# Gaussian splat and wavelet kernel: one exponent table per axis, and four of the eighteen kernel remainders and products on other engines

### What does this kernel compute?

```python
kernel = exp(-0.5 * (xx2 / sx2 + yy2 / sy2)); kernel = kernel / kernel.max()
# shift along one axis, then along the other
gx = gat_w(x0) * (1 - fx) + gat_w(x0 + 1) * fx
kt = gat_h(y0) * (1 - fy) + gat_h(y0 + 1) * fy
out = einsum('bpc,phw->bchw', colors * opacity, kt)
x = x + splat(group_norm(x))              # the first half
x = x + wavelet_convolution(group_norm(x))
```

### Which lines change?

- The constants hold one table of exponents per axis, a ratio of the two bilinear weights per pixel and axis, and one table of the product of the larger-side weights. The four weight tables are gone. An exponent of -1e34 takes the place of the masks. The table that the core loads shrinks from 985 to 449 columns of f32.
- The profiles are made by DVE in one instruction per block (table + ratio * next), in place of three POOL instructions for the columns and eight of DVE for the rows. The opacity is no longer multiplied into the column profile; it enters with the products.
- DVE makes product 0 and products 4 to 17; POOL makes 1, 2 and 3. Products 0 to 3, and remainders 0 and 1, stand ahead of `normalise(0)` on POOL, and roundings 0 and 1 stand between ACT's two passes of statistics.
- DVE subtracts remainders 14 and 17; POOL subtracts the other sixteen.
- `normalise(0)` has one small POOL instruction fewer ahead of the pixels; DVE's and POOL's part of the pixels use (x - mean) * scale and no bias.
- The spread tables are made by POOL. PE turns two groups of tile 0 before its first splat, not three; the order of roundings and turns in the first tile is changed.

```diff
+            pool.wait_ge(prod_rows, 1)
+            pool.wait_ge(gx_done, 1)
+            kernel(1)
+            kernel(2)
+            kernel_lo(0)
+            kernel(3)
+            kernel_lo(1)
             normalise(0)
-            for n in range(CH):
-                kernel_lo(n)
+            for n in range(2, CH):
+                if n not in VECTOR_LO:
+                    kernel_lo(n)
...
+                kernel_hi(0)
+                kernel_hi(1)
                 act.wait_ge(first_step, 2)
                 act.activation(waste0, xs, ACT.Square, bias=first_negm,
                                accum_out=first_stats[:, 2:3]).then_inc(first_sq, 1)
...
-                link(pool.tensor_tensor(rstd, var, mhalf, ALU.pow))
-                pool.tensor_scalar(scale, rstd, XS, None, ALU.mult)
-                pool.tensor_scalar(bias, mean, rstd, -XS, ALU.mult, ALU.mult).then_inc(scale1, 1)
+                pool.tensor_tensor(scale, var, mhalf, ALU.pow).then_inc(scale1, 1)
                 pool.wait_ge(scale1, q + 1)
+                pool.tensor_scalar(bias, mean, scale, -1.0, ALU.mult, ALU.mult).then_inc(bias1, 1)
...
+            for j in range(NJ):
+                ins = dve.scalar_tensor_tensor(gx[:, j], ex[:, j, :, 1:NCW + 1], ratio_x[:, j:j + 1],
+                                               ex[:, j, :, 0:NCW], ALU.mult, ALU.add)
+            ins.then_inc(gx_done, 1)
+            dve.wait_ge(gx_done, 1)
+            kernel(0)
...
-            for n in range(CH):
+            for n in range(POOL_PRODUCTS, CH):
                 kernel(n)
...
+                if n - 2 in VECTOR_LO:
+                    kernel_lo(n - 2)
                 for t, m in LO_AFTER.get(n, []):
                     pixels_lo(t, [m])
+            kernel_lo(CH - 1)
```

More of the change, by code:

```diff
@@ L65 @@
 KOFF = [sum(SIZES[:n]) for n in range(CH + 1)]
+NEVER = -1e34
 def profile_tables(blocks, width, start, pixel):
     first = (PATCH - K) // 2
-    arg = np.zeros((P, blocks, width + 1), np.float32)
-    w0 = np.zeros((P, blocks, width), np.float32)
-    w1 = np.zeros((P, blocks, width), np.float32)
+    arg = np.full((P, blocks, width + 1), NEVER, np.float32)
+    part = np.zeros((P, blocks), np.float64)
     for p in range(P):
         for k in range(blocks):
+            part[p, k] = shift(pixel(p, k)) - np.floor(shift(pixel(p, k)))
             for h in range(width + 1):
-                y = start[k] + h + shift(pixel(p, k))
-                n = int(np.floor(y)) - first
+                n = int(np.floor(start[k] + h + shift(pixel(p, k)))) - first
                 if 0 <= n < K:
                     arg[p, k, h] = -0.5 * (-5.0 + 10.0 * n / (K - 1)) ** 2
[L81 to L84, removed]
+    return arg.reshape(P, -1), part
 EDGE_HI, EDGE_LO = 0, 32
@@ L112, in constants @@
                 inverse[np.arange(C), s, dc, dr, np.arange(C)] = 0.5 * sign
+    argy, party = profile_tables(NA, NRW, [r[0] for r in ROWS], lambda p, a: RB * a + p // CB)
+    argx, partx = profile_tables(NJ, NCW, [c[0] for c in COLS], lambda p, j: CB * j + p % CB)
+    both = ((1 - partx)[:, :, None] * (1 - party)[:, None, :]).reshape(P, CH)
     parts = [np.eye(P, dtype=np.float32)]
-    parts += profile_tables(NA, NRW, [r[0] for r in ROWS], lambda p, a: RB * a + p // CB)
-    parts += profile_tables(NJ, NCW, [c[0] for c in COLS], lambda p, j: CB * j + p % CB)
-    parts += [(-2.0 / PIX * (k == 0)).astype(np.float32)[:, None], np.full((P, 1), -0.5, np.float32)]
+    parts += [(-2.0 / PIX * (k == 0))[:, None], np.full((P, 1), -0.5), np.full((P, 1), GN_EPS / XS ** 2)]
+    parts += [argy, argx, party / (1 - party), partx / (1 - partx), both]
     parts += [inverse.reshape(P, P), edge_table()]
-    return np.ascontiguousarray(np.concatenate(parts, axis=1))
-CONST_W = P + NA * (3 * NRW + 1) + NJ * (3 * NCW + 1) + 2
+    return np.ascontiguousarray(np.concatenate([t.astype(np.float32) for t in parts], axis=1))
+TABLES = P + 3
+CONST_W = TABLES + NA * (NRW + 1) + NJ * (NCW + 1) + NA + NJ + CH
+LATER = GR * PATCH + 2 * P + 1 + EDGE_W
+POOL_PRODUCTS = 4
 def splat_wavelet_kernel(nc, const, x, sigma_x, sigma_y, opacity, dw_w, dw_b, pw_w, pw_b, cv_w, cv_b, out):
@@ L134, in splat_wavelet_kernel @@
         x_sb = sb("x_sb", [P, PAIRS, H // 2 * W])
-        cst = sb("cst", [P, CONST_W])
+        cst = sb("cst", [P, TABLES + LATER])
+        pool_rows = sb("pool_rows", [P, POOL_PRODUCTS, NRW])
         kt = sb("kt", [P, 2, KOFF[-1]], F16)
@@ L182, in splat_wavelet_kernel @@
         ex = prof[:, EY:EY + EX].rearrange("p (j a w) -> p j a w", j=NJ, a=NA)
-        PT = EY + EX
-        ty = prof[:, PT:PT + CH * NRW].rearrange("p (j a h) -> p j a h", j=NJ, a=NA)
-        tx = prof[:, PT + CH * NRW:PT + CH * (NRW + NCW)].rearrange("p (j a w) -> p j a w", j=NJ, a=NA)
         gprof = r_sb[:, 1, :]
@@ L196, in splat_wavelet_kernel @@
         ident = cst[:, 0:P]
[L197 to L206, removed]
+        mean_ll, mhalf, eps_scaled = (cst[:, P + n:P + n + 1] for n in range(3))
+        at = TABLES
+        argy = cst[:, at:at + NA * (NRW + 1)].rearrange("p (a h) -> p a h", a=NA)
+        at += NA * (NRW + 1)
+        argx = cst[:, at:at + NJ * (NCW + 1)].rearrange("p (j w) -> p j w", j=NJ)
+        at += NJ * (NCW + 1)
+        ratio_y, ratio_x, both_parts = cst[:, at:at + NA], cst[:, at + NA:at + NA + NJ], cst[:, at + NA + NJ:CONST_W]
+        waste = cst[:, TABLES:TABLES + GR * PATCH]
+        AROW = TABLES + GR * PATCH
         arow, pws = cst[:, AROW:AROW + P], cst[:, AROW + P:AROW + 2 * P + 1]
         edge_in = cst[:, AROW + 2 * P + 1:AROW + 2 * P + 1 + EDGE_W]
-        assert AROW + 2 * P + 1 + EDGE_W <= at
-        mean_ll, mhalf = (cst[:, at + n:at + n + 1] for n in range(2))
+        assert AROW >= CONST_W
         low = x_sb[0:2 * C, 0, 0:SP].rearrange("p (h w) -> p h w", w=W)
@@ L220, in splat_wavelet_kernel @@
         bank_splat, bank_tr = banks[0:NG], banks[NG:8]
-        ey = psum[:, 2 * 512:2 * 512 + EY].rearrange("p (j a h) -> p j a h", j=NJ, a=NA)
-        gy = psum[:, 4 * 512:4 * 512 + CH * NRW].rearrange("p (j a h) -> p j a h", j=NJ, a=NA)
+        ey = prof[:, 0:EY].rearrange("p (j a h) -> p j a h", j=NJ, a=NA)
         bank_out = banks[0:2]
@@ L246, in splat_wavelet_kernel @@
         ey_done, ex_done = sem("ey_done"), sem("ex_done")
-        opn_done, gx_done = sem("opn_done"), sem("gx_done")
+        gx_done = sem("gx_done")
         omax_done, omax_row = sem("omax_done"), sem("omax_row")
@@ L250, in splat_wavelet_kernel @@
         first_count, first_step, first_sq = sem("first_count"), sem("first_step"), sem("first_sq")
-        var1, scale1, xh_pool, xh_act = sem("var1"), sem("scale1"), sem("xh_pool"), sem("xh_act")
+        var1, scale1, bias1 = sem("var1"), sem("scale1"), sem("bias1")
+        xh_pool, xh_act = sem("xh_pool"), sem("xh_act")
         xh_dve = sem("xh_dve")
-        prod_done, kt_hi_done, kt_lo_done = sem("prod_done"), sem("kt_hi_done"), sem("kt_lo_done")
+        prod_done, prod_pool, prod_rows = sem("prod_done"), sem("prod_pool"), sem("prod_rows")
+        kt_hi_done, kt_lo_done, kt_lo_dve = sem("kt_hi_done"), sem("kt_lo_done"), sem("kt_lo_dve")
         tr_done, xt_hi_done, xt_lo_done = sem("tr_done"), sem("xt_hi_done"), sem("xt_lo_done")
@@ L294, in groups_of @@
             return [g for g, (r0, r1) in enumerate(SPLAT_GROUPS) if max(r0, w0) < min(r1, w1)]
-        FIRST_TURNS = {1: 3, 4: 4}
-        NEXT_TURNS = [{5: 0, 6: 1, 7: 2, 10: 3, 11: 4}, {12: 0, 13: 1, 14: 2, 16: 3, 17: 4},
+        FIRST_TURNS = {0: 2, 2: 3, 4: 4}
+        NEXT_TURNS = [{7: 0, 8: 1, 10: 2, 12: 3, 14: 4}, {12: 0, 13: 1, 14: 2, 16: 3, 17: 4},
                       {3: 0, 4: 1, 5: 2, 7: 3, 8: 4}, {}]
@@ L301, in splat_wavelet_kernel @@
         EXCHANGE, MOMENTS, MOMENTS_IN = (1, 6), (2, 9), (0, 3)
[L303 to L307, removed]
+        HI_AFTER = {5: [(0, 2)], 7: [(0, 3)], 8: [(0, 4)], 9: [(1, 0)], 10: [(1, 1)], 11: [(1, 2)],
+                    13: [(1, 3)], 15: [(1, 4)]}
+        LO_AFTER = {4: [(0, 0), (0, 1)], 6: [(0, 2)], 8: [(0, 3)], 10: [(0, 4)], 11: [(1, 0)], 12: [(1, 1)],
+                    13: [(1, 2)], 15: [(1, 3)], 17: [(1, 4)]}
+        RIGHT_AFTER = 7
         POOL_RESULTS = 2
+        VECTOR_LO = (14, 17)
         LOWER_TURN = NJ * HALF // RB // 4
@@ L481, in _ @@
             sp.dma_start(cvb[:, :], cv_b.rearrange("(o a) -> o a", a=1)).then_inc(w_in, 16)
-            sp.wait_ge(gx_done, 1)
             sp.dma_start(edge_in, const[:, CONST_W + P:CONST_W + P + EDGE_W]).then_inc(edge_row, 16)
@@ L520, in normalise @@
             def normalise(q):
-                rstd, scale, bias = (gn1[:, 8 * q + n:8 * q + n + 1] for n in range(3))
+                scale, bias = (gn1[:, 8 * q + n:8 * q + n + 1] for n in (1, 2))
                 mean, var, negm = (gn1[:, 8 * q + n:8 * q + n + 1] for n in (3, 4, 7))
                 pool.wait_ge(var1, q + 1)
-                link(pool.tensor_tensor(rstd, var, mhalf, ALU.pow))
```

(103 more changed lines are left out.)

### Where does the old version spend its time?

How to read it: one execution, slowest core, us unless ns; L and a number is a source line. 1 busy time by engine, 2 the same in 40 slices (tenths; PEclk the granted TensorE clock), 3 DMA queues, 4 the chain that set the end, 5 groups by cost and what they waited for, 6 DMA issues and landing times.

```text
span 237.8 us, 3442 instructions
## 1 busy us (share of the span) xinstructions
PE 200.6 (84%) x1329; PEld 127.2 (54%) x1329; DVE 185.5 (78%) x233; ACT 120.2 (51%) x230; POOL 123.7 (52%) x82
## 2 busy tenths in 40 slices
PE   0105888889999999999899989899639999999991
PEld 0004667568888988878444544344314445544450
DVE  1787978997299849999699997599969999028084
ACT  2436997521977649032799635722165425332231
POOL 0758999932900081000059964689980699951000
PEclk9999999999999999999999999999967999999998
DMA  7999600000024260000000899996329662296917
GB/s 192 225 237 214 129 3 0 0 3 11 4 86 126 45 154 3 0 3 0 0 1 3 176 182 214 192 212 149 82 47 223 157 123 50 52 236 155 224 32 199
DMA packets 12037, 24.62 MB, mean 104 GB/s; under 512 B 5603, under 2 KB 6645, under 8 KB 10997
## 3 DMA queue, kind: packets, MB, share of 16 engines
q1 hardware_dynamic: 8756, 19.48, 36.9%
q10 hardware_dynamic: 3264, 4.93, 9.1%
HBM read 6.11 MB, written 4.72 MB: 46 GB/s over the span
## 4 chain that ended last, share of the span: by engine, by line
PE 40%; POOL 18%; issue 16%; DVE 12%; DMA 5%; ACT 5%; SPq 2%; DVEq 0%; ACTq 0%; POOLq 0%
PE psum L1000 23%; PE psum L931 13%; DVE psum L1162 9%; POOL kt L538 7%; DMA x_sb<-in_x_dram 4%; PE psum L896 3%; POOL r_sb L373 2%; POOL r_sb L374 2%; DMA ht<-hp 2%; POOL hp L381 2%; POOL hp L382 2%; SPq L427 1%; ACT kt L759 1%; POOL xh_t L565 1%; DVE small L1038 1%
## 5 line engine op out<-in xcount | busy, mean ns | idle before, releaser
L1000 PE MATMUL psum<-xt_u,cv_t 128*128 128x480 f16 (+1 forms) x540 | 107.4, 362 | 9.0 <-ACT kt L759 7.1
L1000 PEld LDWEIGHTS psum<-xt_u,cv_t 128*128 128x128 f16 x540 | 53.2, 99 | 62.6 <-issue 12.8
L931 PE MATMUL psum<-kt,xt_u 128*128 128x280 f16 (+14 forms) x648 | 76.2, 274 | 3.3 <-POOL kt L538 3.2
L1162 DVE SCALAR_TENSOR_TENSOR psum<-xh_t,dwc,psum 128x768 f32<-128x768 f32 (+1 forms) x36 | 64.7, 1821 | 6.8 <-ACT psum L731 6.1
L931 PEld LDWEIGHTS psum<-kt,xt_u 128*128 128x128 f16 x648 | 58.8, 99 | 18.5 <-POOL kt L538 3.6
L759 ACT ACTIVATE kt<-psum,small 128x10 f32<-128x10 f32 (+7 forms) x84 | 30.1, 447 | 37.9 <-PE psum L1000 37.9
L691 ACT ACTIVATE r_sb<-psum,small 128x480 f32<-128x480 f32 (+1 forms) x20 | 12.0, 636 | 27.4 <-PE psum L931 27.4
L1162 DVE SCALAR_TENSOR_TENSOR acc<-xh_t,dwc,acc 128x768 f32<-128x768 f32 (+1 forms) x12 | 21.7, 1836 | 3.2 <-ACT acc L731 2.9
L373 POOL TENSOR_TENSOR r_sb<-x_sb 128x1152 f32<-128x1152 f32 x2 | 5.3, 2638 | 31.9 <-DVE x_sb L1083 31.9
L584 POOL TENSOR_TENSOR hp<-kt 128x1152 f32<-128x1152 f32 x3 | 9.0, 3015 | 14.3 <-DMA kt<-kt 14.3
L742 ACT ACTIVATE xt_u<-psum 128x768 f16<-128x768 f32 x9 | 7.3, 811 | 17.8 <-DVE psum L1162 17.6
(11 more groups left out here) (133 smaller groups left out, 211.4 us busy)
## 6 DMA issues: line engine op xcount, KB each, us to landing
ht<-hp SPq DMA_DIRECT2D x16, 288.0 KB, 5.5
kt<-kt ACTq DMA_DIRECT2D x12, 288.0 KB, 4.6
r_sb<-x_sb SPq DMA_DIRECT2D x12, 288.0 KB, 7.0
out_dram<-r_sb SPq DMA_DIRECT2D x12, 288.0 KB, 4.6
x_sb<-in_x_dram SPq DMA_DIRECT2D x4, 576.0 KB, 13.9
x_sb<-in_x_dram SPq DMA_DIRECT2D x4, 288.0 KB, 5.8
x_sb<-in_x_dram SPq DMA_DIRECT2D x4, 192.0 KB, 7.8
cvw<-in_L_conv_cv_w_dram SPq DMA_DIRECT2D x1, 576.0 KB, 16.7
```

The lines of the kernel that those rows point to most:

```text
L931: last = pe.matmul(o[:, lo - r0:hi - r0, c0:c1], xt[:, xs, t % 2, n, :], src[:, lo - ROWS[a][0]:hi - ROWS[a][0], :], start=(first and (xs, ...
L1000: last = pe.matmul(o[:, h0 - r0:h1 - r0, c0:c1], cv_t[:, ws, t, :], u[:, b % 2, us, h0 + dr:h1 + dr, c0 + dc:c1 + dc], start=(t == TAP_ORD ...
L1162: return dve.scalar_tensor_tensor(rows, tap_in(b, t)[:, g0:g1], tap_w(t), rows, ALU.mult, ALU.add)
```

### How long did it take before?

| what | before |
|---|---|
| median time of three runs | 239.66 us (239.46 to 240.12) |
| profiled execution, its own time | 239.57 us |
| its span in the profile | 237.8 us |
| granted TensorE clock, mean | 0.982 of full speed |
| busy: PE, DVE, POOL, ACT | 200.6, 185.5, 123.7, 120.2 us |
| remainders by POOL (L538), 18 instructions | 28.2 us |

### Faster or slower?

The kernel now needs 4.0% more time.

| what | before | after |
|---|---|---|
| median time | 239.89 us (4 runs, 239.46 to 241.22) | 251.86 us (4 runs, 248.59 to 252.92) |
| ratio to before | 1 | 1.0404, 95% interval 1.0292 to 1.0517 |
| span of the profiled execution | 237.8 us | 251.1 us |
| granted TensorE clock, mean | 0.982 | 0.959 |
| busy: PE, DVE, POOL, ACT | 200.6, 185.5, 123.7, 120.2 us | 205.4, 194.5, 126.6, 120.2 us |

The kernel became slower, by 4.0%.

What follows compares the result with a forecast made beforehand. POOL was taken to bound the kernel where the change acts. Its list would end some 5.6 us earlier; of 4.8 to 5.6 us about 4.5 would reach the end, giving 235.2 us, range 233.2 to 238.0.

Steps and rivals of the forecast that it cites:

- POOL's remainders bound the first tile: First tile: the chain of waits runs through POOL's remainders for 16.79 us unbroken; POOL is busy 26.49 of 27 us.
- PE's 4.8 idle us: First tile's 27 us stretch: PE, busy for 22.22 us, is held up for about 4.8 us.
- moves its end 5.6 us forward: POOL's list behind the statistics: four remainders fewer and one small instruction less end it some 5.6 us earlier.
- The 5.4 us: POOL's list behind the statistics: remainders 14, 17, 0 and 1 leave it, 1.67, 1.25, 1.07 and 1.42 us.
- one small POOL instruction less: POOL's list: one small instruction fewer saves 0.2 to 0.3 us more.
- 1 us of an earlier start: PE's start: one group turned later and a smaller table leaving the images more DMA give about 1 us.
- the tiles behind shift as a whole: Tiles after the first: they are PE's and shift as a whole, so about 4.5 us reach the end.
- would not become the limit: DVE: it gives up four products and takes two remainders, so it should not become the new limit.
- The way to slower that was named: Before normalisation: late column profile delays its start to near 23.6 us; time about 241 us; slower overall given 0.07.

### Why was the prediction wrong?

The forecast was 235.2 us, within 233.2 to 238.0, and 251.86 us were measured. The main cause of the outcome is the order of the lists in the first tile. The diff moves tile 1's five turns in PE's list from behind splats 5, 6, 7, 10 and 11 to behind 7, 8, 10, 12 and 14, and in ACT's list it moves the roundings of those turned pixels the other way, from behind products 11, 12, 13, 15 and 16 to behind 9, 10, 11, 13 and 15, so that they stand ahead of roundings that POOL needs next. Each engine then waits for the next one round a ring, and POOL, which was to be relieved, waits 7.8 us for ACT, where it had waited 0.4. With only these turns, their roundings and their subtractions put back the kernel took 245.01 us, and with the slower form below already undone they are worth 7.0 us by the ratios (247.67 and 240.48 us, 1.0328 and 1.0035 of the kernel before).

- That POOL's remainders bound the first tile before the change was right: POOL was busy for 26.49 of 27 us there. That PE's 4.8 idle us there were all POOL's was not: by that trace 3.2 us were waits for POOL and 1.4 for DVE.
- That taking four remainders off POOL's later list moves its end 5.6 us forward was wrong, and this is the step that failed. It added up durations of a list and took for granted that the list runs without waits. The last remainder by POOL ended at 53.1 us, where it had ended at 49.8. The 5.4 us did leave the list, but POOL's waits for ACT grew from 0.4 to 7.8 us and its part of the pixels from 1.4 to 2.9. The changed order of turns and roundings had been put at nothing, without asking which remainder each turn now waits for, and which rounding stands behind it.
- That one small POOL instruction less saves 0.2 to 0.3 us was wrong, and it missed the larger part of the same edit. From the power of the variance to POOL's pixels it was 1.25 us before (18.22 to 19.47) and 1.33 us after (17.76 to 19.09). (x - mean) * scale on POOL took 2.94 and 4.30 us, and x * scale + bias 0.99 and 1.36 us in the run that put it back. Once the turns are early this is worth 4.1 us of the kernel's time by the ratios (245.01 and 240.48 us, 1.0208 and 1.0035 of the kernel before). Part of it is DVE's: a scaling of 128 elements beside the second of these took 3.66 us in the changed kernel and 4.18 us with the turns put back, where it took 0.28 before. Part is another such encounter: with the turns put back DVE's remainder 14 took 4.12 us beside POOL's remainders and held PE up for 0.91 us, and with the form undone as well it took 1.17.
- That PE could follow by 4.8 us of idle time and 1 us of an earlier start was too generous. The first splat did come earlier, at 21.64 us against 23.57. But with turns and form both undone, POOL's last remainder ended 3.9 us sooner than before the change, and PE's second exchange of moments came 2.0 us sooner: PE then waited for the pixels, through DVE and ACT.
- That the tiles behind shift as a whole was wrong. The 2.0 us were lost within 15 us, where DVE's and POOL's sums, which had followed each other, came to the same time: two DVE sums of 0.66 us took 2.44 and 2.56. Kept apart by one more wait on POOL, they took 0.66 again, and the lead went into a wait of 2.70 us for a DMA; the time stayed at 240.26 us.
- That DVE, with four products fewer behind the statistics (three went to POOL, one stayed on DVE ahead of them), would not become the limit was wrong at the start of tile 1. With turns and form undone, giving both remainders back to POOL made the kernel 1.7 us faster by the ratios (238.93 against 240.48 us, 0.9962 and 1.0035 of the kernel before). In the trace DVE came 2.5 us sooner to the work of tile 1, and PE's wait for the pixels of tile 2 fell from 2.72 to 0.95 us.
- The way to slower that was named, a late start of the normalisation, did not occur: it began at 17.76 us, before the change at 18.22 us.

What these runs account for: 3.7 of the 4.0 per cent go with the turns and the form. With remainders 14 and 17 back on POOL as well, what is left of the change is 0.4% faster than the kernel before (0.9962, interval 0.9933 to 0.9991). The share of the lower clock (0.50 from 50 to 56 us, on a PE that had been waiting) was not measured by itself. With turns and form undone the granted clock from 49 to 67 us was 1.00, so the lower clock there is contained in the parts above. The earlier products, the single table and the smaller load were not run alone.

### What carries over to other kernels?

When a diff moves positions in the fixed lists of several engines, follow one item round all the lists before adding up durations: what does this turn wait for, what stands behind the one who waits for it, and who needs that next. Relief of the busiest engine is worth no more than the gap to the next limit; here it was 2.0 of 5.6 us at PE's second exchange and nothing at the end of the kernel. A rewritten elementwise form is a new instruction with a duration of its own, and on POOL it has to be measured before it stands on the critical path.

### What did the runs show of the hardware that had not been expected?

- POOL's tensor-scalar with subtract and then multiply took 2.94 us for 768 elements per partition and 4.30 us for 1152 in the changed kernel; in two other runs with the same form 2.94 and 4.29. That is 3.5 ns for each further element: (4.30 - 2.94) us / 384. With multiply and then add, and the same instruction of DVE beside the first of them, it took 0.99 and 1.36 us, 1.0 ns for each further element; in the kernel before, where DVE's part of the pixels ran beside them (19.40 to 20.08 us), the 768 elements took 1.38. On DVE the same change of form cost nothing: its 768 elements took 0.68 us in either.
- An instruction of DVE can take the time of POOL's beside it. The 128-element scaling of 0.28 us took 3.66 and 4.18 us beside POOL's 4.30 us; beside POOL's instruction of 1.31 to 1.36 us it took 0.28 us when it began just ahead, and 1.19 us when it began 0.2 us behind. DVE's remainder of 784 elements took 1.17, 1.84 and 4.12 us in three of the kernels, with POOL's remainders beside it.
